# Transposes and router logits of a routed FFN in one product, the first EMA scans in other steps, gates in half places

### What does this kernel compute?

```python
# A: a damped moving average along each sequence (2 states), then SiLU
k = einsum('dnl,dn->dl', p * beta * exp(t * log(1 - p * a)), gamma * SCALE)
A = silu(causal_conv(xn, k) + xn * omega)

# M: 4 rounds over the 4096 tokens, E = 4 experts, the two best of each token
for r in range(4):
    logits = flat @ Wg[r] + bg[r]
    vals, idx = top_k(logits, 2)
    w = softmax(vals)
    cw = sum(one_hot(idx, 4) * w[..., None], axis=1)
    hmid = gelu(einsum('nh,ehf->enf', flat, W1) + b1)     # F = 512
    y = einsum('enf,efh->enh', hmid, W2) + b2
    cur = cur + einsum('ne,enh->nh', cw, y)
```

### Which lines change?

- In phases 0 to 5, the transposes that put the state back into rows and the logits are one product. The stationary operand is a 128x128 tile of the state's high part, then of its low part, and the moving operand is the identity with the round's router weights beside it (136 columns). `R` names such a piece, of two tiles; there are eight in a phase. ScalarE's copy of it takes the logits into the row buffer, where VectorE reads them. Rows are 141 wide in place of 133.
- The scans and sums of the moving average's first chunk in a phase stand in other steps; classes and counts stand ahead of the gates' values, which with the table's `restart` in bf16 and some shared buffers are the rest of VectorE's part.
- The four places for broadcast gates are eight half places, an X or H job takes one, and each broadcast's step is computed from when its place is free. The second H job uses the weights of the first.
- The residual of the last two phases is loaded in turn 9 and not 2 (the row of `X_BACK_TURN`).

```diff
+GATE_HALVES = 2 * GR
 TR = 4
-RW = 133
+LOGITS = 2 * E
+XL = P + LOGITS
+ID_COL = XL
+GATE_COL = XL + 1
+RW = XL + 1 + E
 WIDE = RW + P
-ID_COL = 128
-GATE_COL = 129
+PAIR_TILES = 2
...
-X_BACK_TURN = 2
+X_BACK_TURN = 9
...
+def gate_places():
+    last, places, before = [-1] * GATE_HALVES, [], []
+    for j, job in enumerate(JOBS):
+        size = job.n // HALF
+        first = min(range(0, GATE_HALVES, size), key=lambda h: (max(last[h:h + size]), h))
+        places.append(first)
+        before.append(max(last[first:first + size]))
+        last[first:first + size] = [j] * size
+    return places, before
+
+
+GATE_PLACE, GATE_BEFORE = gate_places()
+
+
+def gate_issue_turn(j):
+
+    job = JOBS[j]
+    if job.turn < 2:
+        return 1
+    known = X_READ[job.i] + 1 if job.kind == "X" else job.turn - 1
+    return min(job.turn, max(2, known, GATE_BEFORE[j] + GR - FIRST[job.p]))
+
+
+GATE_TURN = {j: gate_issue_turn(j) for j in range(DENSE, NJ)}
...
-    "P": (43, 45, 51, 53), "P copy": (46, 48, 53, 57), "P split": (44, 46, 49, 55),
-    "P logits": (46, 51, 54, 57), "I": (46, 52, 55, 59), "I copy": (49, 55, 59, 62),
-    "I split": (47, 56, 59, 63), "G": 49, "G copy": 52, "ema": (22, 25, 27, 30, 34, 36), "ema tanh": 36,
-    "A": 39, "A add": 41, "gates": (7, 8, 8, 10), "tanh": 13, "weights": 15, "count": 16, "ranks": 15,
-    "places": (17, 18), "pairs": (22, 22), "order": 23, "pick": 27, "jobs": 31, "table": 35,
-    "scatter": (19, 20, 20, 20, 21, 23, 24, 24, 25, 27, 31, 33, 35, 35, 40, 42), "ema 2": (2, 3, 4, 5, 6, 9),
+    "P": (43, 45, 51, 53), "P split": (44, 46, 49, 55), "R": (47, 48, 50, 51, 54, 55, 57, 58),
+    "R copy": (50, 51, 53, 54, 57, 58, 60, 61), "I": (46, 52, 56, 59), "I copy": (49, 55, 59, 62),
+    "I split": (47, 56, 59, 63), "G": 49, "G copy": 52, "ema": (28, 29, 31, 40, 41, 43), "ema tanh": 43,
+    "A": 43, "A add": 45, "gates": (9, 10, 11, 13), "tanh": 16, "weights": 18, "classes": 11, "count": 12, "ranks": 12,
+    "places": (14, 15), "pairs": (21, 22), "order": 23, "pick": 27, "jobs": 31, "table": 35,
+    "scatter": (18, 18, 19, 19, 20, 21, 22, 23, 24, 25, 26, 28, 29, 31, 32, 33), "ema 2": (2, 3, 4, 5, 6, 9),
     "ema tanh 2": 8, "A 2": 11, "A add 2": 14}
...
-        T_AT["P", _p, _b] = ph(_p, steps_of(_p)["P"][_b])
         T_AT["I", _p + 1, _b] = ph(_p, steps_of(_p)["I"][_b])
         COPY_AT["I", _p + 1, _b] = ph(_p, steps_of(_p)["I copy"][_b])
         S_AT["I", _p + 1, _b] = ph(_p, steps_of(_p)["I split"][_b])
         if _p in FINAL_PHASES:
+            T_AT["P", _p, _b] = ph(_p, SORTED["P"][_b])
             ADD_AT["P", _p, _b] = ph(_p, BEFORE_LAST["P add"][_b])
         else:
-            COPY_AT["P", _p, _b] = ph(_p, steps_of(_p)["P copy"][_b])
             S_AT["P", _p, _b] = ph(_p, steps_of(_p)["P split"][_b])
-            L_AT["P", _p, _b] = ph(_p, steps_of(_p)["P logits"][_b])
+            for _k in range(_b * TILES // PAIR_TILES, (_b + 1) * TILES // PAIR_TILES):
+                T_AT["R", _p, _k] = ph(_p, steps_of(_p)["R"][_k])
+                COPY_AT["R", _p, _k] = ph(_p, steps_of(_p)["R copy"][_k])
...
+        ident_wg = sb("ident_wg", [P, XL], F32R)
         bg_bc = sb("bg_bc", [P, R, E])
-        side = sb("side", [P, P])
+        ema = sb("ema", [P, T])
+        side = ema[:, 2 * P:3 * P]
...
-        below_sel = sb("below_sel", [P, NT, E])
+        below_sel = rank
...
-        restart = sb("restart", [P, CLASSES, NT])
+        restart = sb("restart", [P, CLASSES, NT], BF16)
...
+        def gate_of_job(j):
+            return gate_bc[:, GATE_PLACE[j] * HALF:GATE_PLACE[j] * HALF + JOBS[j].n]
+
+        def second_half(job):
+
+            return job.kind == "H" and job.i == 1
+
         def slot(job):
-            return (FIRST[job.p] + job.turn - DENSE) % WR
+            return (FIRST[job.p] + job.turn - second_half(job) - DENSE) % WR
...
-                wait(sp, combined, j - GR + 1)
+                wait(sp, combined, GATE_BEFORE[j] + 1)
...
+            def gates_of_turn(job):
+
+                for k, turn in GATE_TURN.items():
+                    if JOBS[k].p == job.p and turn == job.turn:
+                        broadcast_gate(k)
...
-                    broadcast_gate(j)
+                    gates_of_turn(job)
                     job_weights(j, 0)
-                else:
+                elif not second_half(job):
                     job_weights(j, 0)
                     if job.turn == 0:
                         load_sorted(job.p)
                     if job.turn > 1:
-                        broadcast_gate(j)
+                        gates_of_turn(job)
                     job_weights(j, 1)
                 if job.turn == 1:
                     gates_out(("G", job.p, 0))
-                    broadcast_gate(j - 1)
-                    broadcast_gate(j)
+                    gates_of_turn(job)
                 for b in range(B):
...
+            def pick_weights(r):
+
+                if r == 1:
+                    pool.tensor_copy(ident_wg[:, 0:P], ident[:])
+                else:
+                    pool.wait_ge(spare_full, T_TURN["R", 2 * r - 3, NT // PAIR_TILES - 1] + 1)
+                pool.tensor_copy(ident_wg[:, P:XL], wg_split[:, r].rearrange("p s e -> p (s e)").bitcast(F32)
+                                 ).then_inc(picked_wg, 1)
...
-                    dst = rows[g][:, tiles_of(b), 0:H]
-                    src = spare[:].rearrange("p (t h) -> p t h", h=H)
+                    tiles = tiles_at(name)
+                    dst = rows[g][:, tiles[0]:tiles[-1] + 1, 0:XL]
+                    src = spare[:, 0:len(tiles) * XL].rearrange("p (t w) -> p t w", w=XL)
...
-                    misc_written("gates", n)
+                    if key[0] == "N":
+                        misc_written("gates", n)
+                        by_hi, by_lo = (logit_ps[g][:, here, k, :] for k in range(2))
+                    else:
+                        dve.wait_ge(spare_free, T_TURN["R", key[1], NT // PAIR_TILES - 1] + 1)
+                        by_hi, by_lo = (rows[g][:, here, P + k * E:P + (k + 1) * E] for k in range(2))
                     bias = bg_bc[:, r:r + 1, :].broadcast_to([P, nt, E])
-                    dve.tensor_tensor(lg[:, here, :], logit_ps[g][:, here, 0, :], bias, ALU.add).then_inc(gate_step, 1)
+                    dve.tensor_tensor(lg[:, here, :], by_hi, bias, ALU.add).then_inc(gate_step, 1)
                     dve.wait_ge(gate_step, g0 + 1)
-                    dve.tensor_tensor(lg[:, here, :], logit_ps[g][:, here, 1, :], lg[:, here, :],
-                                      ALU.add).then_inc(logits_taken, 1)
+                    dve.tensor_tensor(lg[:, here, :], by_lo, lg[:, here, :], ALU.add).then_inc(logits_taken, 1)
...
-            def classes(n):
+            def classes(p, n):
+                dve.wait_ge(gate_step, GATE_STEPS * n + 9)
...
-                        if n in GROUP_GATES:
-                            classes(n)
+                for p, n in SORT_GATE.items():
+                    if CLASSES_AT[p] == s:
+                        classes(p, n)
...
+            def rows_and_logits(name):
+
+                p, k = name[1:]
+                g, r = PHASES[p]
+                pe.wait_ge(cur_ready, S_TURN["P", p, k * PAIR_TILES // TILES] + 1)
+                pe.wait_ge(picked_wg, r + 1)
+                for i, t in enumerate(tiles_at(name)):
+                    here = slice(t * P, (t + 1) * P)
+                    dst = spare[:, i * XL:(i + 1) * XL]
+                    pe.matmul(dst, cur_hi[g][:, here], ident_wg[:], start=True, stop=False)
+                    ins = pe.matmul(dst, cur_lo[g][:, here], ident_wg[:], start=False, stop=True)
+                ins.then_inc(spare_full, 1)
```

More of the change, by code:

```diff
@@ L133 @@
     "first gates": ((0, 0, 1, 1), (9, 9, 10, 10), (27, 28, 29, 29)), "first tanh": (3, 12, 31),
[3 rows of a table removed]
-    "sorted G copy": 60, "gates": (24, 24, 26, 27), "tanh": 28, "weights": 28, "count": 28, "ranks": 27,
+    "first weights": (3, 11, 30), "G": (4, 12, 30, 38), "G copy": (6, 14, 34, 42), "P split": (23, 36, 53, 68),
+    "R": (26, 27, 37, 39, 57, 58, 69, 70), "R copy": (29, 30, 40, 42, 60, 61, 72, 73), "pick weights": 20,
+    "I": (55, 61, 59, 63), "I copy": (58, 64, 62, 66), "I split": (59, 63, 63, 67), "sorted G": 60,
+    "sorted G copy": 63, "gates": (24, 24, 26, 27), "tanh": 28, "weights": 28, "classes": 28, "count": 28, "ranks": 27,
     "places": (31, 32), "pairs": (43, 45), "order": 46, "pick": 49, "jobs": 49, "table": 52,
@@ L234, in sort_steps @@
     return {p: ph(p - 1, n) if isinstance(n, int) else [ph(p - 1, k) for k in n] for p, n in found.items()}
-COUNT_AT, RANK_AT, PLACE_AT = sort_steps("count"), sort_steps("ranks"), sort_steps("places")
+CLASSES_AT, COUNT_AT, RANK_AT, PLACE_AT = sort_steps("classes"), sort_steps("count"), sort_steps("ranks"), sort_steps("places")
 PAIRS_AT, ORDER_AT, PICK_AT = sort_steps("pairs"), sort_steps("order"), sort_steps("pick")
@@ L242 @@
```

(51 more changed lines are left out.)

### Where does the old version spend its time?

The page is one execution under the profiler, slowest core; times in us unless marked ns, Lnnn a source line. Parts: engine busy times, 40 slices in busy tenths (PEclk is TensorE's granted clock), DMA queues, the critical chain, the costliest instruction groups (busy, mean ns, idle before and its releaser), DMA issues.

```text
span 620.0 us, 11145 instructions
## 1 busy us (share of the span) xinstructions
PE 590.3 (95%) x3284; PEld 494.6 (80%) x3284; DVE 477.1 (77%) x1081; ACT 507.4 (82%) x982; POOL 394.5 (64%) x404
## 2 busy tenths in 40 slices
PE   8899999999999999999999999999999999899993
PEld 8578887878887888788888888787888888678882
DVE  6997966689985998679986998759775776567673
ACT  4889788888897879878897879878897888678882
POOL 6657478452884558744784558757785668586254
PEclk9989999999999999999999999999999999999997
DMA  8301034765966789676966789677876789799961
GB/s 233 110 26 44 2 97 116 235 225 210 349 249 223 260 319 353 222 242 235 350 265 209 279 319 355 200 265 290 338 286 229 276 318 372 250 240 326 365 232 34
DMA packets 74009, 148.01 MB, mean 239 GB/s; under 512 B 8743, under 2 KB 42718, under 8 KB 69470
## 3 DMA queue, kind: packets, MB, share of 16 engines
q1 hardware_dynamic: 66116, 135.17, 61.7%
q0 software_dynamic: 7360, 11.87, 6.7%
q10 hardware_dynamic: 474, 0.28, 0.2%
HBM read 37.42 MB, written 13.14 MB: 82 GB/s over the span
## 4 chain that ended last, share of the span: by engine, by line
PE 55%; POOL 17%; DMA 9%; DVE 6%; issue 5%; ACT 3%; POOLq 1%; SPq 1%; DVEq 0%; ACTq 0%
POOL sorted_rows L877 9%; PE z L1576 8%; PE y L1603 8%; PE y L1600 8%; PE y L1601 8%; PE z L1586 8%; PE z L1583 8%; POOL state L857 5%; PE spare L1498 4%; PE misc L1520 2%; DMA w_job<-w_all 2%; DMA rows<-sorted_rows 2%; DVE h_lo L1395 2%; PE misc L1519 2%; DMA sorted_rows<-rows,position_i 2%
## 5 line engine op out<-in xcount | busy, mean ns | idle before, releaser
L1395 DVE TENSOR_TENSOR h_lo<-z,h_hi 128x512 fp32r<-128x512 f32 (+1 forms) x432 | 250.3, 591 | 79.3 <-ACT h_hi L1042 77.3
L1040 ACT ACTIVATE z<-z,w_job 128x512 f32<-128x512 f32 (+1 forms) x368 | 213.3, 580 | 52.3 <-PE z L1586 40.9
L1042 ACT CAST h_hi<-z 128x512 fp32r<-128x512 f32 (+1 forms) x432 | 222.1, 514 | 13.7
L857 POOL TENSOR_TENSOR state<-state,weighted 128x512 f32<-128x512 f32 (+1 forms) x90 | 108.3, 1204 | 77.6 <-DVE weighted L1320 76.4
L1576 PE MATMUL z<-cur_hi,w_job 128*128 128x512 f32 (+2 forms) x368 | 137.1, 372 | 1.5 <-DMA w_job<-w_all 1.5
L1603 PE MATMUL y<-h_lo,w_job 128*128 128x512 f32 (+1 forms) x368 | 129.9, 353 | 5.6 <-DVE h_lo L1395 5.5
L1600 PE MATMUL y<-h_hi,w_job 128*128 128x512 f32 (+1 forms) x368 | 128.4, 349 | 0.0
L1583 PE MATMUL z<-cur_hi,w_job 128*128 128x512 f32 (+2 forms) x368 | 128.4, 349 | 0.0
L1586 PE MATMUL z<-cur_lo,w_job 128*128 128x512 f32 (+2 forms) x368 | 128.3, 349 | 0.0
L1601 PE MATMUL y<-h_hi,w_job 128*128 128x512 f32 (+1 forms) x368 | 128.2, 348 | 0.0
L877 POOL DMA_INDIRECT sorted_rows<-rows,position_i x96 | 101.8, 1061 | 31.8 <-issue 16.6
(11 more groups left out here) (177 smaller groups left out, 785.8 us busy)
## 6 DMA issues: line engine op xcount, KB each, us to landing
w_job<-w_all SPq DMA_DIRECT2D x35, 1026.5 KB, 5.6
w_job<-w_all SPq DMA_DIRECT2D x57, 514.5 KB, 5.5
w_job<-w_all SPq DMA_DIRECT2D x57, 512.0 KB, 4.8
gate_bc<-gate_rows SPq DMA_DIRECT2D x71, 256.0 KB
rows<-sorted_rows SPq DMA_DIRECT2D x24, 266.0 KB, 4.0
gate_bc<-gate_rows SPq DMA_DIRECT2D x37, 128.0 KB
sorted_rows<-rows,position_i POOLq DMA_INDIRECT x96
rows<-wide_rows SPq DMA_DIRECT2D x4, 266.0 KB, 4.8
```

Of the source, the lines that this page charges most:

```text
L857: pool.tensor_tensor(state[job.g][:, cols_at], before, weighted[:, j % TR, 0:job.n], ALU.add).then_inc(added, 1)
L1040: nc.scalar.activation(zs, zs, ACT.Gelu_apprx_tanh, bias=bias).then_inc(gelu_done, 1)
L1042: nc.scalar.copy(h_hi[:, s % ZR, 0:job.n], zs).then_inc(hi_act, 1)
L1395: dve.tensor_tensor(h_lo[:, s % ZR, 0:job.n], zs, hs.bitcast(F32), ALU.subtract).then_inc(lo_done, 1)
```

### How fast was the old version?

| what | before |
|---|---|
| median of 3 runs | 621.25 us (618.06 to 628.32) |
| the profiled execution, its own time | 621.68 us |
| its span in the profile | 620.0 us |
| TensorE busy (PE) | 590.3 us, 95% of the span |
| ScalarE busy (ACT) | 507.4 us, 82% |
| VectorE busy (DVE) | 477.1 us, 77% |
| GpSimd busy (POOL) | 394.5 us, 64% |
| TensorE's granted clock, mean | 0.992 |

### Faster or slower?

The kernel now needs 1.8% more time.

The changed kernel takes 631.85 us (median of 10 runs, 630.52 to 634.28) against 621.66 us for the kernel before on the same chip (10 runs). The ratio is 1.0176, with a 95% interval of 1.0155 to 1.0197: slower by about 10 us, clear of the noise, and still within 2%. The profiled execution took 634.02 us, 2.2 us over the median, with a span of 632.3 us.

What follows compares the result with a forecast made beforehand. The prediction took TensorE, busy for 95% of the span, to bound the kernel. Savings of 6 us of work, 4 and 1.5 us of waits, less 1.5 us given back, made 10 us: from 621 to 611 us, between 602 and 630.

Steps and rivals of the forecast that it cites:

- the merge saves TensorE's work: TensorE, transposes and logits per 512-column block: 1.1 us in place of about 1.3, saving 0.25 us, over 24 blocks 6 us.
- a narrow product might pay four times the rate per column: TensorE's 136-column fp32r products: 0.245 us each, a block 0.8 us longer, 19 us over 24 blocks, ending near 636 us.
- VectorE's denser order may give back 1.5 us, with ScalarE's copies: VectorE's closer pieces and ScalarE's eight 272-column copies for four of 512 a phase: may give 1.5 us back.
- the earlier scatters feed no wait and cost nothing: Earlier scatters, like earlier classes and positions: they feed no wait that lasts, so nothing was counted for them.
- the moved scans give 4 us: Scans moved to steps of 512-column jobs: 4 us of TensorE's 6.9 us waiting for the low part of h gone.
- the late residual and the second H job without weights give 1.5 us: Later residual and second H job without a weight load: bear on TensorE waits of 1.6 and 1.5 us, 1.5 taken.
- a time within 2%: Whole kernel: chance 0.48 for within 2%, beside 0.38 for faster and 0.14 for slower by over 2%.

### Why was the prediction wrong?

The prediction was 611 us, from 621, with a range of 602 to 630; the kernel took 631.85 us against 621.66 us. The main cause: the merged product brings the logits to VectorE later, through ScalarE's copy. The last products for the logits stood in step 5 of the phase that follows; now the last copy stands in step 9. So the gates moved from steps 7, 8, 8, 10 to 9, 10, 11, 13 of each sorted phase, and there VectorE falls behind with the low part of h, for which TensorE waits. The kernel before with only these steps changed (and the two behind them, tanh and values) took 632.77 us against 620.74 us, and lost 12.3 us in steps 11 to 17.

Losses by steps are found by comparing the time between the same two steps in two profiles, summed over phases 1 to 6. For the changed kernel they nearly add up: about 11 us won by the merge and 3.4 us by the moved scans, against 17.3 us lost in steps 11 to 17, 7.4 us in steps 43 to 45 and 2.9 us in the last phase; the span is 12.3 us longer.

- **That the merge saves TensorE's work.** Right, and undersized. The prediction had 0.25 us a block of 512 columns and 6 us in all; it saves about 0.45 us a block, 11 us in all, as a piece of two tiles costs 0.44 us and not 0.54 us.
- **That a narrow product might pay four times the rate per column.** This was the named way to a slower kernel, and it did not happen: products of 136 columns start 0.11 us apart. The time came out on the slower side for another reason, and lies near the 636 us named for this case by chance.
- **That VectorE's denser order may give back 1.5 us, with ScalarE's copies.** This is the step that failed. Steps 11 to 17 of the phases lost 17.3 us: 13.0 us stay when only the classes, count and positions go back to their old steps (627.93 us against 622.01 us), which are the gates' steps, and 4.3 us are those of that early sort, pressed in behind them. In phase 3 of the kernel before, VectorE was already busy for 13.65 of the 14.16 us from step 6 to step 17. Its 77% over the whole span hides this stretch, and the prediction did not ask what the moved gates would be standing among: jobs of 256 columns follow from step 16 on, whose steps last 0.71 us and leave nothing to catch up with.
- **That the earlier scatters feed no wait and cost nothing.** Wrong both ways. They hold GpSimd, so the state's additions come late, and VectorE and then TensorE wait at step 44: 7.4 us lost in steps 43 to 45, and 7.9 us came back there when the scatters alone went back. But they also pay: that kernel took 639.51 us against 622.01 us, since the sorted rows then landed late and TensorE waited 10.2 us for them, 2.4 us in the kernel before. With TensorE's own stretch shorter (30.9 to 31.0 us in place of 32.5 us from step 17 to 46) and the scatters as long as ever (25.8 to 25.9 us), these had become the limit.
- **That the moved scans give 4 us.** Near: the step in which the scan stood gave 3.4 us over four phases. But waits for the low part of h grew elsewhere, and came to 20.5 us in all in place of 6.9 us.
- **That the late residual and the second H job without weights give 1.5 us.** Wrong. The last phase lost 2.9 us. The wait of 1.6 us for the last phases' rows is gone, but one of 2.3 us for a job's weights stands right behind the late load, and behind it TensorE ran at a granted clock of 0.50 from 600.0 to 603.3 us, the lower of its two levels, 1.2 and 2.4 GHz; a step there took 2.56 us and not 1.39 us. The page TensorE: Matmul & The Clock Gate of the Trainium skill (section What's actually happening) names the same two states, idle at 1.2 GHz and busy at 2.4 GHz; the trace agrees, with stretches granted 1.00 and 0.50. With the sort's and the scatters' steps put back, the kernel took 631.81 us with this load in turn 9 and 631.80 us with it in turn 2: its place makes no difference that can be measured.

The prediction also gave its highest chance, 0.48, to a time within 2%, and 1.0176 lies there. That is luck: it stood for a gain smaller than forecast, and a loss of over 20 us on VectorE and GpSimd beside a gain of 14 us was not among its ways.

What moves the changed kernel's clock is seen here (stretch, its length, TensorE's busy us and instructions, granted clock, DMA share, GB/s), the second line being the wait for the weights and the last one lying within the third:

```profile
590.00:596.70 6.70, 6.29 (x37) 1.00 1.12 347
596.70:599.10 2.40, 0.12 (x2) 1.00 0.93 357
599.10:603.00 3.90, 3.90 (x11) 0.61 0.80 275
600.00:603.30 3.30, 3.30 (x9) 0.50 0.81 283
```

Open: the last phase's H job and the gates' half places were not run alone; no wait for gates is among the larger ones of the changed kernel. What would be left of the merge's gain with its pieces, and so the gates, in earlier steps, and with scatters early enough but not dense, was not tried.

### What carries over to other kernels?

Before moving a piece in an engine's fixed order, add up that engine's work in the steps it goes to, not over the span: 13.65 of 14.16 us were taken here, and moving the gates' operations, 3.8 us a phase when nothing slows them, by two or three steps cost TensorE 12 us over six phases. When data takes a longer way (here the logits through a copy into SBUF), what must follow it moves too, and that can cost more than the work that was saved. And when the bounding engine gets quicker in a stretch, look at the chain beside it that must end in the same stretch: its end turns into the new wait.

### What did the runs show of the hardware that was not expected?

Small VectorE operations with both inputs in SBUF took up to six times their time beside GpSimd's additions. For three of the gates' lines, here are the shortest, median and longest duration in ns; in the changed kernel:

```profile
L1228 DVE TENSOR_TENSOR lg<-rows,lg x6: 249/1282/1292, 141.7 to 496.0; 128x64 f32<-128x64 f32 x6
...
L1242 DVE TENSOR_TENSOR below<-lg,top x10: 164/856/991, 18.4 to 500.8; 128x64 f32<-128x64 f32 x7, 128x16 f32<-128x16 f32 x2, 128x32 f32<-128x32 f32 x1
...
L1255 DVE TENSOR_TENSOR rank<-below,gap x10: 175/1020/1032, 19.1 to 504.8; 128x64 f32<-128x64 f32 x7, 128x16 f32<-128x16 f32 x2, 128x32 f32<-128x32 f32 x1
```

and the same three in the kernel before:

```profile
L1162 DVE TENSOR_TENSOR lg<-misc,lg x10: 175/224/226, 16.0 to 487.0; 128x64 f32<-128x64 f32 x7, 128x16 f32<-128x16 f32 x2, 128x32 f32<-128x32 f32 x1
...
L1177 DVE TENSOR_TENSOR below<-lg,top x10: 164/216/999, 17.9 to 489.9; 128x64 f32<-128x64 f32 x7, 128x16 f32<-128x16 f32 x2, 128x32 f32<-128x32 f32 x1
...
L1190 DVE TENSOR_TENSOR below_sel<-below,gap x10: 174/224/227, 18.7 to 493.2; 128x64 f32<-128x64 f32 x7, 128x16 f32<-128x16 f32 x2, 128x32 f32<-128x32 f32 x1
```

In the changed kernel 17 operations of these three lines last over 0.8 us. Each starts inside an operation of GpSimd with two inputs and ends within 0.1 us of its end. In phase 3 of the changed kernel, the first ran from 284.08 for 1.28 us and the third from 293.43 for 1.02 us, beside these:

```profile
283.99 1.28 POOL L914 TENSOR_TENSOR state<-state,weighted 128x512 f32<-128x512 f32 x1 [2.13 <-DVE weighted L1386]
288.83 1.39 POOL L894 TENSOR_TENSOR cur_lo<-state,cur_hi 128x512 fp32r<-128x512 f32 x1 [3.55 <-DVE cur_hi L1374]
293.09 1.28 POOL L914 TENSOR_TENSOR state<-state,weighted 128x512 f32<-128x512 f32 x1 [2.87 <-DVE weighted L1386]
```

The first of the three lines read PSUM before and never lasted over 226 ns. The page SBUF — State Buffer of the Trainium skill (section SBUF: two separate sides) describes a port pair shared by VectorE and GpSimd as "an exclusive lock, not a bandwidth split": an operation with two SBUF inputs is blocked until a GpSimd operation that reads SBUF ends. The trace agrees, with 0.22 us against 0.86 to 1.28 us. The low part of h, which has one input in PSUM, was never slowed: the 43 of its 512-column operations that lie wholly inside such GpSimd operations took 0.69 us at most, as all others did. Taking every VectorE operation that lasted over 0.12 us longer than the shortest of its shape and line, the excess from step 5 to step 17 is 0.7 us a phase in the kernel before (phases 2 to 4), 1.8 us with the gates alone later, and 2.5 us in the changed kernel. Of the 2.7 us a phase that the later gates alone cost in these phases, some 1.1 us (1.8 less 0.7) would be this blocking and the rest the bare lack of time. That is an estimate; no run separates the two.
